# Masks on TensorE, one k piece multiplied in fp32 as it landed, and new orders at both ends of layer 0's attention

### What is the reference?

```python
# block 1: cross attention, 32 heads of 128, weights 4096 x 512 each for q, k, v, out
h = layernorm(x); xq = rmsnorm(h) * ln_weight
q, k, v = xq @ w_q.T, ctx @ w_k.T, ctx @ w_v.T
score = where(mask, q @ k.T + position_bias, -inf)
attn = where(mask, softmax(score), 0) @ v
x = x + h + attn @ w_out.T
# block 2: ffn in int8: weights and layernorm(x) rounded per row, product, scaled back
# block 3: cross attention, 32 query heads of 16, 8 key/value heads, own Wq, Wk, Wv, Wo
# block 4: x @ W.T + bias + sum over 8 adapters of weight_n * (x @ A_n.T) @ B_n.T
```

### What was edited?

The masks of groups 0 to 2 are put into the scores' PSUM bank by one bf16 matmul each (identity times mask), and GpSimd adds masks for groups 3 to 7 alone. The k piece of group 2 is no longer split: TensorE multiplies it in fp32 from the raw buffer. At the start, x's transposes move into the k projection, VectorE's order changes, and the first two groups' ScalarE and VectorE orders change. At block 1's end ScalarE copies the attention of group 6 ahead of group 7's exponentials, and rounds the last o piece after them; the last attention goes to two banks and is copied by halves. The rounding of Wq moves behind the small k's copy, its low part on GpSimd behind the quantized x, the adapters' scaling goes from VectorE to ScalarE, and the small k's low part goes later on VectorE. Declarations are left out below.

```diff
 DIRECT = ("wkv", 0)
+WHOLE = ("k", 2)
 QUARTERED = PIECES[0:6]
...
-KEEP_START = [10, 3, 3]
+KEEP_START = [10, 7]
+MASK_PE = 3
 KEEP_UNITS = [0, 1, 0]
...
         SC = [pS, pT, pK]
+        LAST = (pA, pX)
...
                 return kv_done, 1
+            if piece == WHOLE:
+                return done["k"], WHOLE[1] + 1
             return place(lo_sem, lo_on, piece)
...
             pool.wait_ge(mb_done, 1)
-            add_mask(0)
-            for g in range(1, G):
+            for g in range(MASK_PE, G):
                 add_mask(g)
...
-            lo(("wq1", 0))
             power(1)
...
             pool.tensor_scalar(rsq[:, :], rs[1][:, :], 1.0 / QMAX, None, ALU.mult).then_inc(rs_qmax, 1)
+            pool.wait_ge(xq_done, 2)
+            lo(("wq1", 0))
...
             pool.wait_ge(k1_hi, 1)
+            block_diagonal(0, 0)
+            power(2)
             pool.wait_ge(k1_lo, 1)
-            pool.wait_ge(xq_done, 2)
-            for i in range(2):
-                block_diagonal(0, i)
-            power(2)
+            block_diagonal(0, 1)
             for i in range(2):
...
             for c in range(DC):
-                act.activation(xT[0][:, c, :], chunked(pX)[:, c, :], ACT.Copy, scale=lnw_col[:, c:c + 1])\
+                act.activation(xT[0][:, c, :], chunked(pS)[:, c, :], ACT.Copy, scale=lnw_col[:, c:c + 1])\
                     .then_inc(x_hi, 1)
...
             evac_q(0)
-            hi(("q", 1))
-            evac_qT(0)
+            act.wait_ge(*landed(("q", 1)))
+            for c, cols in enumerate(QUARTERS):
+                copy(part(("q", 1), 0)[:, cols], source(("q", 1))[:, cols], quarter_hi)
+                if c == 1:
+                    evac_qT(0)
...
             exps(0)
-            hi(("k", 2))
             evac_v(1)
             evac_qT(1)
+            hi(("q", 2))
             evac_probs(0)
-            hi(("q", 2))
             hi(("v", 2))
-            for g in range(1, G - 2):
-                if g > 1:
-                    attn_hi(g - 1)
+            evac_k(2)
+            exps(1)
+            attn_hi(0)
+            evac_kT(2)
+            hi(("o", 0))
+            hi(("k", 3))
+            evac_v(2)
+            evac_probs(1)
+            evac_qT(2)
+            hi(("q", 3))
+            hi(("v", 3))
+            for g in range(2, G - 2):
+                attn_hi(g - 1)
                 exps(g)
-                if g == 1:
-                    attn_hi(0)
                 evac_k(g + 1)
...
             hi(("o", G - 2))
+            attn_hi(G - 2)
+            exps(G - 1)
             hi(("o", G - 1))
-            exps(G - 1)
-            attn_hi(G - 2)
+            evac_probs(G - 1)
             act.wait_ge(kv_done, 1)
...
             copy(v1[:, :, 0:HD1], pK[:, P:KVN].rearrange("p (g d) -> p g d", g=KVH), v1_out)
-            hi(("wq1", 0))
-            evac_probs(G - 1)
-            attn_hi(G - 1)
+            for e in range(2):
+                act.wait_ge(pv_done, G + e)
+                copy(aT[1][0][:, PAIRS[e], :], chunked(LAST[e])[:, PAIRS[e], :], a_hi)
             act.wait_ge(k1t_done, 1)
             copy(k1[0][:, :, :], pQ[:, 0:2 * P].rearrange("p (r n) -> p r n", r=2), k1_hi)
+            hi(("wq1", 0))
+            act.wait_ge(lora_in, 32)
+            act.wait_ge(loraw_in, 16)
+            act.activation(lora_up, lora_up, ACT.Copy, scale=lora_weight[:, :]).then_inc(up_scaled, 1)
             for i in range(2):
...
                 wait(pe, qT_out, g)
-                if g == 0:
-                    pe.wait_ge(x_lo, DC)
                 transposes(pX, lambda i: Ksb[:, i * P:(i + 1) * P], tk_done)
...
+            def open_scores(g):
...
+                wait(pe, biased, g)
+                pe.wait_ge(mask_b_done, 1)
+                pe.matmul(pS[:, :].rearrange("p (i n) -> p i n", i=GH), identb[:, :],
+                          mask_b[:, :].unsqueeze(1).to_broadcast([P, GH, P]), start=True, stop=False)
...
                     cols = slice(i * P, (i + 1) * P)
-                    mm = pe.matmul(pS[:, cols], qT[:, cols], kT[:, cols], start=True, stop=True)
+                    mm = pe.matmul(pS[:, cols], qT[:, cols], kT[:, cols], start=(g >= MASK_PE),
+                                   stop=(g >= MASK_PE or i == GH - 1))
                 mm.then_inc(sc_done, 1)
...
+            def open_and_scores(g):
+                open_scores(g)
+                scores(g)
...
                     cols = slice(i * P, (i + 1) * P)
-                    mm = pe.matmul(pA[:, cols], V[g % 2][:, cols], PT[:, cols], start=True, stop=True)
-                mm.then_inc(pv_done, 1)
+                    bank = LAST[i // 2] if g == G - 1 else pA
+                    mm = pe.matmul(bank[:, cols], V[g % 2][:, cols], PT[:, cols], start=True, stop=True)
+                    if i == GH - 1 or (g == G - 1 and i == GH // 2 - 1):
+                        mm.then_inc(pv_done, 1)
...
             warm(KEEP_START[1])
-            pe.wait_ge(xn_done, 1)
-            transposes(pX, lambda c: xn[:, c * P:(c + 1) * P], xt_done)
-            warm(KEEP_START[2])
-            project("k", 0)
...
+            def transpose_xn():
+                pe.wait_ge(xn_done, 1)
+                transposes(pS, lambda c: xn[:, c * P:(c + 1) * P], xt_done)
...
+            project("k", 0, meanwhile=transpose_xn)
             project("v", 0)
...
             transpose_q(0)
+            open_scores(0)
...
             transpose_q(1)
-            transpose_probs(0)
-            project("k", 2, meanwhile=lambda: scores(1))
+            pe.wait_ge(k_out, 2)
+            pe.wait_ge(*landed(WHOLE))
+            for c in range(DC):
+                mm = pe.matmul(pK[:, :], craw[:, c, :], source(WHOLE)[:, c * GC:(c + 1) * GC],
+                               start=(c == 0), stop=(c == DC - 1))
+                if c == 0:
+                    open_and_scores(1)
+                if c == 1:
+                    transpose_probs(0)
+            mm.then_inc(done["k"], 1)
             attend(0)
...
                     attend(g)
+                    if g + 1 < MASK_PE:
+                        open_scores(g + 1)
                     scores(g + 1)
...
             transpose_k1()
-            output(G - 1)
...
+            w = weights(("o", G - 1))
+            pe.wait_ge(*hi_ready(("o", G - 1)))
+            for c in range(DC):
+                pe.wait_ge(a_hi, G + c // 2)
+                pe.matmul(pY[:, :], aT[1][0][:, c, :], w[0][:, c, :], start=False, stop=False)
+            pe.wait_ge(*lo_ready(("o", G - 1)))
+            for c in range(DC):
+                pe.matmul(pY[:, :], aT[1][0][:, c, :], w[1][:, c, :], start=False, stop=False)
+            pe.wait_ge(a_lo, G + 1)
+            for c in range(DC):
+                mm = pe.matmul(pY[:, :], aT[1][1][:, c, :], w[0][:, c, :], start=False, stop=(c == DC - 1))
+            mm.then_inc(done["o"], 1)
...
             pe.wait_ge(qT_out, G)
+            pe.wait_ge(a_lo, G + 1)
             lora(0, pX)
-            pe.wait_ge(a_lo, G)
             lora(1, pA)
...
-            dve.wait_ge(c_hi, 1)
-            sub_hi(cT[1][:, :, :], craw[:, :, :], cT[0][:, :, :], c_lo)
             dve.wait_ge(rs_done, 1)
...
             dve.tensor_scalar(xn[:, :], h, r2[:, :], None, ALU.mult).then_inc(xn_done, 1)
-            dve.wait_ge(y_open, 1)
-            dve.tensor_tensor(pY[:, :], y[:, :], h, ALU.add).then_inc(y_init, 1)
+            dve.wait_ge(c_hi, 1)
+            sub_hi(cT[1][:, :, :], craw[:, :, :], cT[0][:, :, :], c_lo)
             dve.wait_ge(lnw_spread, 1)
...
             split(("k", 0))
+            dve.wait_ge(y_open, 1)
+            dve.tensor_tensor(pY[:, :], y[:, :], h, ALU.add).then_inc(y_init, 1)
             dve.wait_ge(lnw_out, 1)
-            split(("v", 0))
             for c in range(DC):
                 dve.wait_ge(x_hi, DC)
-                dve.scalar_tensor_tensor(xT[1][:, c, :], chunked(pX)[:, c, :], lnw_col[:, c:c + 1],
+                dve.scalar_tensor_tensor(xT[1][:, c, :], chunked(pS)[:, c, :], lnw_col[:, c:c + 1],
                                          xT[0][:, c, :].bitcast(F32), ALU.mult, ALU.subtract).then_inc(x_lo, 1)
+            split(("v", 0))
             split(("q", 0))
             dve.wait_ge(mask_in, 16)
+            dve.tensor_scalar(mask_b[:, :], mask8[:, :], NEG, -NEG, ALU.mult, ALU.add).then_inc(mask_b_done, 1)
             dve.tensor_scalar(mb[:, :], mask8[:, :], NEG, -NEG, ALU.mult, ALU.add).then_inc(mb_done, 1)
...
                 dve.wait_ge(sc_done, g + 1)
-                dve.wait_ge(masked, g + 1)
+                if g < MASK_PE:
+                    dve.wait_ge(pb_in[g % 2], 16 * (g // 2 + 1))
+                wait(dve, masked, g + 1 - MASK_PE)
                 if g == 0:
...
                 dve.wait_ge(lora_done, c + 1)
-                dve.tensor_tensor(w1, bank[:, :], w1, ALU.add).then_inc(w1_merged, 1)
+                dve.scalar_tensor_tensor(w1, bank[:, :], LORA_SCALE, w1, ALU.mult, ALU.add).then_inc(w1_merged, 1)
...
```

(29 more changed lines are left out.)

### What did one profiled run look like?

The page is one execution under the profiler, slowest core; times in us unless marked ns, Lnnn a source line. Parts: engine busy times, 40 slices in busy tenths (PEclk is TensorE's granted clock), DMA queues, the critical chain, the costliest instruction groups (busy, mean ns, idle before and its releaser), DMA issues.

```text
span 173.9 us, 2531 instructions; the slowest of 8 cores (171.6 to 173.9 us)
## 1 busy us (share of the span) xinstructions
PE 164.9 (95%) x884; PEld 131.9 (76%) x884; DVE 142.7 (82%) x188; ACT 126.1 (72%) x232; POOL 42.5 (24%) x44
## 2 busy tenths in 40 slices
PE   5999999899999999999999999999989877999993
PEld 1558887687788888888888888888766374999763
DVE  0498879979999889989969999958969698966282
ACT  2177988999986996996996997599926327894010
POOL 2230040400400700200300043100197459481010
PEclk9999999999999999999999999999999999999699
DMA  4999999999999999999999999999962000000001
GB/s 112 267 339 315 317 356 343 332 341 360 324 349 349 341 347 332 343 332 329 317 335 330 341 334 344 356 333 328 266 205 60 0 4 0 0 6 0 0 0 60
DMA packets 7789, 42.38 MB, mean 244 GB/s; under 512 B 1121, under 2 KB 1377, under 8 KB 3170
## 3 DMA queue, kind: packets, MB, share of 16 engines
q1 hardware_dynamic: 7632, 41.96, 72.7%
q10 hardware_dynamic: 146, 0.26, 0.6%
HBM read 41.96 MB, written 0.26 MB: 243 GB/s over the span
## 4 chain that ended last, share of the span: by engine, by line
PE 68%; DVE 11%; DMA 11%; ACT 5%; SPq 2%; issue 2%; DVEq 0%; ACTq 0%
DMA raw<-in_w 11%; PE pY L586 10%; PE pQ L586 10%; PE pK L586 10%; PE pV L586 10%; PE pA L665 4%; PE pS L650 4%; DVE w_lo L934 3%; PE pX L629 3%; PE pX L864 3%; PE pY L887 3%; ACT w_hi L394 2%; PE pT L629 2%; SPq L275 1%; PE pV L849 1%
## 5 line engine op out<-in xcount | busy, mean ns | idle before, releaser
L934 DVE TENSOR_TENSOR w_lo<-raw,w_hi 128x2048 fp32r<-128x2048 f32 (+1 forms) x50 | 78.6, 1610 | 8.0 <-ACT w_hi L394 7.8
L394 ACT ACTIVATE w_hi<-raw 128x512 fp32r<-128x512 f32 (+1 forms) x56 | 69.0, 1276 | 4.1 <-DMA raw<-in_w 4.1
L357 POOL TENSOR_TENSOR pb<-pb,mb 128x512 f32<-128x512 f32 x8 | 15.6, 1946 | 83.5 <-DMA pb<-in_pos_bias 83.5
L349 POOL TENSOR_TENSOR w_lo<-raw,w_hi 128x512 fp32r<-128x512 f32 x12 | 17.5, 1477 | 19.3 <-ACT w_hi L394 19.3
L433 ACT ACTIVATE Pr<-S,nmax 128x128 f32<-128x128 f32 x32 | 12.5, 392 | 5.8 <-DVE nmax L1000 5.8
L586 PE MATMUL pY<-w_hi,aT_hi 128*128 128x512 f32 x32 | 9.4, 414 | 0.8 <-ACT aT_hi L394 0.8
L586 PE MATMUL pY<-w_lo,aT_hi 128*128 128x512 f32 x32 | 8.9, 401 | 0.0
L665 PEld LDWEIGHTS pA<-PT,V 128*128 128x128 f32 x64 | 8.3, 191 | 0.8 <-ACT PT L394 0.2
L586 PE MATMUL pY<-w_hi,aT_lo 128*128 128x512 f32 x32 | 8.6, 392 | 0.0
L665 PE MATMUL pA<-PT,V 128*128 128x128 f32 x64 | 8.4, 275 | 0.0
L650 PE MATMUL pS<-kT,qT 128*128 128x128 f32 x64 | 8.4, 275 | 0.0
(11 more groups left out here) (273 smaller groups left out, 373.2 us busy)
## 6 DMA issues: line engine op xcount, KB each, us to landing
raw<-in_w SPq DMA_DIRECT2D x32, 1024.0 KB, 10.4
pb<-in_pos_bias SPq DMA_DIRECT2D x8, 256.0 KB, 11.5
spare<-in_ffn_w SPq DMA_DIRECT2D x1, 1024.0 KB, 12.2
raw<-in_wq SPq DMA_DIRECT2D x1, 1024.0 KB, 9.1
raw<-in_wo SPq DMA_DIRECT2D x1, 1024.0 KB, 7.7
raw<-in_w1T SPq DMA_DIRECT2D x1, 1024.0 KB, 7.5
raw<-in_wkv SPq DMA_DIRECT2D x1, 768.0 KB, 11.6
y<-in_x ACTq DMA_DIRECT2D x1, 256.0 KB, 5.7
```

The lines of the kernel that those rows point to most:

```text
L349: ins = pool.tensor_tensor(part(piece, 1)[:, c * n:(c + 1) * n], src[:, c * n:(c + 1) * n], part(piece, 0)[:, c * n:(c + 1) * n].bitcast(F ...
L357: pool.tensor_tensor(bias, bias, mb[:, :].unsqueeze(1).to_broadcast([P, GH, P]), ALU.add)\
L394: act.activation(dst, src, ACT.Copy).then_inc(said, 1)
L934: dve.tensor_tensor(dst, src, hi.bitcast(F32), ALU.subtract).then_inc(said, 1)
```

### What were the times without the change?

| | before |
|---|---|
| time, median of 3 runs | 174.65 us (174.58 to 174.76) |
| profiled execution, its own time | 175.82 us |
| its span on the slowest core | 173.9 us (cores: 171.6 to 173.9) |
| PE busy | 164.9 us (95%) |
| VectorE, ScalarE, GpSimd busy | 142.7, 126.1, 42.5 us |
| HBM read | 41.96 MB, 243 GB/s over the span |
| chain that ended last | PE 68%, DVE 11%, DMA 11%, ACT 5% |

### Faster or slower?

Faster: a run takes 0.98% less time than it did.

The changed kernel takes 0.9902 of the time of the kernel before, 95% interval 0.9873 to 0.9930, over 18 executions of each: about 1.7 us less of 174.65, or 172.9 us. Forecast were 173.7 us, 172.7 to 174.8, so the measured time lies 0.2 us inside the lower end of the range. Ratios here leave out disturbed executions, so they need not be the quotient of two medians (174.19 and 175.85 us over all 18).

A forecast was written before the change was run, and what follows sets the result against it. TensorE was taken to bound the kernel, back to back from about 34 to 115 us, then a ScalarE and VectorE chain. 174.65 + 0.2 - 1.2 + 0.2 = 173.85 us; likeliest 173.7, range 172.7 to 174.8 us.

The forecast's parts named there:

- The end worth 1.2 us: End of block 1: attention 6 copied first, last attention by halves, adapter scaling off VectorE; together about 1.2 us earlier.
- Copying attention 6 first, about 0.3 us: End of block 1: copying attention 6 first takes about 0.3 us off output 6.
- The last attention in halves, most of 0.56 us: End of block 1: the last attention by halves takes most of the 0.56 us wait off output 7.
- The adapters' scaling off VectorE: Ahead of the layer statistics: VectorE's 1.18 us scaling leaves the chain, so the statistics follow the earlier output at once.
- The start losing 0.2 us: First groups: v sooner against TensorE's added work, x's transposes' new order roughly balancing; net 0.2 us lost.
- That the stretch carries an earlier entry through: About 34 to 115 us: TensorE works back to back, so the start reaches the end only through entry time and added work.
- TensorE's added work, 1.7 us: Start: three mask matmuls at 0.23 us, 0.7 us; group 2's k piece in fp32, 3.8 instead of 2.77 us, 1.0 more.
- The next v ready 1.5 us sooner by undisturbed splits: Group 1's v: about 1.5 us sooner, with two masks gone beside VectorE's splits and group 2's k piece not split.
- GpSimd's later split of Wq, charged 0.2 us: From quantized x, 134.3 to 139.3 us, projection near 139.9: fits narrowly; 0.2 us charged, also for VectorE slowed beside it.
- The rival: Wq split slowed beside VectorE to 7.2 us, projection waits 1.6 us, kernel 175.4 us; slower by over 0.2%: chance 0.13.

### Why was the prediction right in direction, and where its terms missed?

The change makes the kernel faster, ratio 0.9902 (0.9873 to 0.9930), 1.7 us of 174.65; forecast was 0.95 us. **The main cause is the order of ScalarE's work at the end of block 1.** Before, ScalarE rounded the last o piece, for whose transfer it waited up to 0.95 us on six of the 8 cores, and did group 7's exponentials, both ahead of the copy of attention 6, on which TensorE's next output product hangs; TensorE waited 0.21 to 1.90 us there, median 0.7. The kernel before with the new orders alone (attention 6 first, then exponentials, then the piece; Wq's rounding and split later) had ratio 0.9888 (0.9837 to 0.9939), and this wait was gone on all cores. The orders, the last attention in halves and the adapters' scaling on ScalarE together, with nothing of the start, had 0.984 (0.977 to 0.991).

The marks below are medians of 8 cores. The first is the start of TensorE's small k/v product for block 3, which stands just ahead of the output product of group 6; then come the first transposes of the int8 block's weight and those of its quantized x.

- **The end worth 1.2 us: the right place, too small.** The stretch from the k/v product to x's transposes fell from 10.61 + 4.12 to 9.08 + 3.86 us, 1.8 us.
  - *Copying attention 6 first, about 0.3 us: mis-sized, 0.87 us.* It was read from the slowest core, where TensorE waited only 0.21 us. On another core it waited 1.90 us, because ScalarE stood 0.95 us for the last o piece's transfer. With the orders alone the step behind the k/v product took 9.74 instead of 10.61 us, and the cores, which had spread over 10.03 to 11.79 us, lay within 0.04 us. The wait itself makes up 0.7 of the 0.87 us; this run also moves Wq's rounding to a later place, and the rest was not taken apart. Where the slowest of eight cores counts, such a spread costs time too. Rounding that piece ahead again, in the changed kernel, cost 0.59 us of this step (9.67 against 9.08) and brought the spread back, there mostly because group 7's exponentials came later and TensorE waited for their probabilities; in time it had 0.9934 (0.9891 to 0.9977) against 0.9905 (0.9867 to 0.9942), which does not tell them apart.
  - *The last attention in halves, most of 0.56 us: right.* With the orders but without halves the 0.56 us wait was still there on every core. With them it is gone and the step is 9.74 - 9.08 = 0.66 us shorter.
  - *The adapters' scaling off VectorE: wrong cause.* The next step did shrink, 4.12 to 3.86 us. But with the scaling left on VectorE and only the orders changed it was 3.85 us: there the scaling took 0.48 us instead of 1.18, as GpSimd no longer split Wq beside it, and VectorE was idle 0.58 us before the statistics. GpSimd's order gave this gain; ScalarE's taking over gave nothing. The Trainium skill, "SBUF — State Buffer", section "SBUF: two separate sides", has VectorE and GpSimd share a port pair by an exclusive lock, when VectorE's instruction is in a two-port mode or has two SBUF inputs. The 1.18 against 0.48 us, and the 3.60 against 2.50 us of a split with and without a mask beside it, agree with such a lock in kind.
- **The start losing 0.2 us: wrong sign in the traces, and not to be seen in the time.** Four traces with the new start reach the k/v product at 120.44 us in the mean (120.22 to 120.75), four with the old at 120.77 (120.62 to 120.90): 0.3 us won, though the two ranges overlap a little, and the same 0.3 us are there already where TensorE enters its busy stretch, at 37.65 to 38.00 against 37.93 to 38.39 us. That the stretch carries an earlier entry through held: the waits in it are 0 to 0.8 us a core, 0 in the median core of nearly every trace.
  - *TensorE's added work, 1.7 us: too high.* The masks cost 0.22 us each, as forecast, but the fp32 piece took 3.44 us and not 3.8, as it was doubled from a row of 1.89 us whose end overlaps what follows; in the chain of waits of the kernel after that product counts 1.73 us, twice of which is 3.46. Together that is 0.66 + 0.67 = 1.3 us. The Trainium skill, "FP8 and Floating Point Precision", section "TensorE Precision Notes", gives true fp32 four passes through the array; the trace agrees roughly, with 0.86 us a chunk where one fp32r term takes 2.77/12 = 0.23 us, 3.7 times less.
  - *The next v ready 1.5 us sooner by undisturbed splits:* the splits beside masks did go from 3.60 to 2.5 us. A net gain of 0.3 us on 1.3 us of added work makes the splits and the new orders worth about 1.6 us, an estimate; they were not run apart. With the masks back on GpSimd the changed kernel came to the k/v product at 120.98 us, and its ratio was 0.9873 (0.9807 to 0.9938).
  - *What it is worth as time:* the changed kernel had 0.9902 and 0.9905, the kernel before with the end's changes alone 0.984 with an interval (0.977 to 0.991) that holds both. Put alone into the kernel before, the start part made it slower, ratio 1.0075 (1.0032 to 1.0118). ScalarE's wait for the last o piece rose from 0.41 to 1.05 us, and the step behind the k/v product from 10.61 to 11.47 us. The prediction took an earlier entry into TensorE's busy stretch for an earlier end; with the old order it was not, as the last o piece did not come sooner: its transfer was issued at 108.0 to 108.6 us (medians of 8 cores) in all nine traces, with either start. On the slowest core of that trace the granted clock also fell, to 0.59 and 0.56 in two stretches of 2 us behind a wait of 1.97 us, which cost it 1.6 us more.
- **GpSimd's later split of Wq, charged 0.2 us: it cost nothing.** It took 4.95 us, as forecast, and ended at 138.54 us, and the projection that needs it began at 138.85 us. The interval from x's transposes to that projection is 5.46 us before and after. The rival, a split at the mask's slowed pace of 7.2 us and 175.4 us in all, did not come: beside VectorE's short operations there it ran at its fast pace. The slowed pace is real: in its old place beside VectorE's longer work the same split took 7.40 us. The margin is 0.3 us. (The rival's own terms, 174.65 + 0.2 - 1.2 + 1.6, give 175.25 us.)

So of the sum only the term of the halves came as forecast. The copy of attention 6, the start and the charge for Wq all missed toward too small a gain, and the range of 172.7 to 174.8 us held the 172.9 us by 0.2 us.

What stays open: why the last o piece lands 0.5 us later with the start part alone than in the kernel before, of which 0.4 us are a later issue; why one core's clock fell there; and whether the start part is worth anything in time.

### What carries over to other kernels?

On an engine that serves several others in a fixed order, put nothing that waits for a transfer ahead of the short copy on which the bottleneck engine hangs, even if the core that ends last shows no wait. Read a wait on all cores before it is priced: the slowest core at the end need not be the one that waits longest at the place that is changed. And time gained ahead of a stream of transfers that does not come sooner can be given back at the first instruction that waits for it: mend that place first. After mending, look which path the engine waits on next: here it was the copy of one attention first and the probabilities of the next group behind it.

### What did the runs show that was not expected?

- A part of a good change can be a loss by itself: the changes at the start alone 1.0075, the whole 0.9902.
- VectorE's scaling of 128 x 512 fp32 values by a per-partition scalar took 1.18 us beside GpSimd's subtraction and 0.48 us without it; GpSimd's four subtractions of a 128 x 512 piece took 7.40 us there and 4.95 us behind the quantized x.
- In each trace one core, and three where the last o piece was rounded ahead again, lost 1.6 us near the end, before and after alike (from the Wq projection to the end 28.75 us on the others, 30.3 us there). In the kernel after it is core 0, where three matmuls of block 3's output took 1.47 us, on core 1 0.93 us. Their rows:

```profile
159.00 1.47 PE L945 MATMUL pY<-w_hi,aT_hi 128*128 128x512 f32 x3
```

```profile
158.17 0.93 PE L945 MATMUL pY<-w_hi,aT_hi 128*128 128x512 f32 x3
```

The granted clock of core 0 was 1.00 from 152 to 159 us, with TensorE busy all the time, then 0.59, 0.50, 0.50 and 0.71 in the next four microseconds (0.50 is the lower of the two levels, 1.2 GHz), and 1.00 again up to 170 us; that of core 1 was 1.00 up to 168 us. Such a core is the slowest of its trace in most of the runs, and every kernel has one, so it explains no difference between them.
